# A decoder on one core: the marks of the alignment's first 72 rows made between its forward waves

## What was changed

The compares (`is_le`) are cut at rows 28, 56 and 72; the first three pieces are placed between forward waves, after waves 31, 59 and 75, and GpSimd makes the product, the complement and the difference of those 72 rows. Only rows 72 to 91 go through VectorE and ScalarE as before. Four memsets move to before the first wave.

```diff
+        MARKS = (0, 28, 56, 72)
...
+        def marks_pool(g, own, w0, w1):
+
+            def step_(ins):
+                own(ins)
+                own.wait()
+
+            g.wait_ge(up_made, MARKS.index(w1))
+            diag, up = step[:, w0:w1, 1, 0:LW], step[:, w0:w1, 0, 0:LW]
+            step_(g.tensor_tensor(diag, diag, up, ALU.mult))
+            step_(g.tensor_scalar(left[:, w0:w1, LW:0:-1], up, -1.0, 1.0, ALU.mult, ALU.add))
+            g.tensor_tensor(up, up, diag, ALU.subtract).then_inc(marked, 1)
...
-            for i, (w0, w1) in enumerate(((0, WAVES // 2), (WAVES // 2, WAVES))):
-                a.wait_ge(up_made, i + 1)
-                a.activation(left[:, w0:w1, LW:0:-1], step[:, w0:w1, 0, 0:LW], ACT.Identity, bias=ones[:, 0:1],
-                             scale=-1.0).then_inc(left_made, 1)
+            a.wait_ge(up_made, len(MARKS))
+            a.activation(left[:, MARKS[-1]:, LW:0:-1], step[:, MARKS[-1]:, 0, 0:LW], ACT.Identity, bias=ones[:, 0:1],
+                         scale=-1.0).then_inc(left_made, 1)
...
+            v.memset(left[:, WAVES - 1, 0:1], 0.0).then_inc(edges_made, 1)
+            v.memset(step[:, :, 0, LW:LW + 1], 0.0).then_inc(edges_made, 1)
+            v.memset(step[:, WAVES - 1, 1, LW:LW + 1], 0.0).then_inc(edges_made, 1)
+            v.memset(back4, 0.0).then_inc(edges_made, 1)
             v.wait_ge(skew_loaded, 16 * LAST)
...
-            waves(1, 20)
+            def came_up_to(w1):
+                w0 = MARKS[MARKS.index(w1) - 1] if w1 < WAVES else MARKS[-1]
+                own.wait()
+                v.wait_ge(row_kept, w1)
+                if w0 == 0:
+                    own(v.tensor_tensor(came_up[:, 0], upper, costs[:, 1, 0:LW], ALU.is_le))
+                    w0 = 1
+                v.tensor_tensor(came_up[:, w0:w1], d_skew[:, w0 - 1:w1 - 1, :], costs[:, w0 + 1:w1 + 1, 0:LW],
+                                ALU.is_le).then_inc(up_made, 1)
+
+            waves(1, 8)
+            came_up_to(MARKS[1])
+            waves(8, 15)
+            came_up_to(MARKS[2])
+            waves(15, 19)
+            came_up_to(MARKS[3])
+            waves(19, 20)
             split_dve_total(v, own)
             waves(20, 22)
             split_dve(v, own)
             waves(22, WAVES // 4)
-            v.wait_ge(row_kept, WAVES)
...
-            middle_wave = WAVES // 2
-            for w0, w1 in ((1, middle_wave), (middle_wave, WAVES)):
-                v.tensor_tensor(came_up[:, w0:w1], d_skew[:, w0 - 1:w1 - 1, :], beside[:, w0:w1],
-                                ALU.is_le).then_inc(up_made, 1)
-            v.wait_ge(up_made, 2)
-            own(v.tensor_tensor(came_diag, came_diag, came_up, ALU.mult))
-            own.wait()
-            for i, (w0, w1) in enumerate(((0, middle_wave), (middle_wave, WAVES))):
-                v.wait_ge(left_made, i + 1)
-                own(v.tensor_tensor(came_up[:, w0:w1], came_up[:, w0:w1], came_diag[:, w0:w1], ALU.subtract))
-
-            own(v.memset(left[:, WAVES - 1, 0:1], 0.0))
-            own(v.memset(step[:, :, 0, LW:LW + 1], 0.0))
-            own(v.memset(step[:, WAVES - 1, 1, LW:LW + 1], 0.0))
-            own(v.memset(back4, 0.0))
+
+            came_up_to(WAVES)
+            w0 = MARKS[-1]
+            v.wait_ge(up_made, len(MARKS))
+            own(v.tensor_tensor(came_diag[:, w0:], came_diag[:, w0:], came_up[:, w0:], ALU.mult))
+            own.wait()
+            v.wait_ge(left_made, 1)
+            own(v.tensor_tensor(came_up[:, w0:], came_up[:, w0:], came_diag[:, w0:], ALU.subtract))
+            v.wait_ge(marked, len(MARKS) - 1)
+            v.wait_ge(edges_made, 4)
             own.wait()
...
         def finish_pool(g):
             dtw_pool(g)
+            own = Own(g, pool_marks)
+            for w0, w1 in zip(MARKS[:2], MARKS[1:3]):
+                marks_pool(g, own, w0, w1)
             split_pool(g)
+            marks_pool(g, own, *MARKS[2:])
             experts_setup_pool(g)
```

More of the change, by code:

```diff
@@ L1391, in program @@
         up_made, left_made = k_psum, v_psum
+        edges_made = cx_split
+        marked, pool_marks = cx_kept, cx_turned
+        MARKS = (0, 28, 56, 72)
         dtw_done, path_in = sem("dtw_done"), (sem("path_in"), pv_psum, att_ready, at_psum)
@@ L1579, in dtw_dve @@
             waves(22, WAVES // 4)
-            v.wait_ge(row_kept, WAVES)
-            beside = costs[:, 1:, 0:LW]
+            came_up_to(WAVES)
+            w0 = MARKS[-1]
+            v.wait_ge(up_made, len(MARKS))
+            own(v.tensor_tensor(came_diag[:, w0:], came_diag[:, w0:], came_up[:, w0:], ALU.mult))
             own.wait()
-            own(v.tensor_tensor(came_up[:, 0], upper, beside[:, 0], ALU.is_le))
-            own.wait()
-            middle_wave = WAVES // 2
-            for w0, w1 in ((1, middle_wave), (middle_wave, WAVES)):
-                v.tensor_tensor(came_up[:, w0:w1], d_skew[:, w0 - 1:w1 - 1, :], beside[:, w0:w1],
-                                ALU.is_le).then_inc(up_made, 1)
-            v.wait_ge(up_made, 2)
-            own(v.tensor_tensor(came_diag, came_diag, came_up, ALU.mult))
-            own.wait()
-            for i, (w0, w1) in enumerate(((0, middle_wave), (middle_wave, WAVES))):
-                v.wait_ge(left_made, i + 1)
-                own(v.tensor_tensor(came_up[:, w0:w1], came_up[:, w0:w1], came_diag[:, w0:w1], ALU.subtract))
-            own(v.memset(left[:, WAVES - 1, 0:1], 0.0))
-            own(v.memset(step[:, :, 0, LW:LW + 1], 0.0))
-            own(v.memset(step[:, WAVES - 1, 1, LW:LW + 1], 0.0))
-            own(v.memset(back4, 0.0))
+            v.wait_ge(left_made, 1)
+            own(v.tensor_tensor(came_up[:, w0:], came_up[:, w0:], came_diag[:, w0:], ALU.subtract))
+            v.wait_ge(marked, len(MARKS) - 1)
+            v.wait_ge(edges_made, 4)
             own.wait()
```

## The program it belongs to

```python
def _dtw_cost(D):                      # D: 77 x 1024 distances of one batch entry
    row0 = jnp.cumsum(D[0])
    def row_step(prev_row, d_row):
        first = d_row[0] + prev_row[0]
        def col_step(left, inp):
            d_ij, up, diag = inp
            r = d_ij + jnp.minimum(jnp.minimum(up, left), diag)
            return (r, r)
        ...
def _backtrack(R, T1, T2):
    def step(carry, _):                # from the last cell back to the origin
        ...
        choice = jnp.argmin(jnp.stack([cd, cu, cl]))     # diagonal, up, left
        ni = jnp.where(choice <= 1, i - 1, i)
        nj = jnp.where((choice == 0) | (choice == 2), j - 1, j)
```

## Where the time went without the edit

| what | value |
|---|---|
| median of 3 runs | 3216.59 us (3211.52 to 3217.14) |
| the profiled execution | 3211.83 us, span 3210.1 us |
| busy over the span | PE 87%, DVE 74%, ACT 43%, POOL 20% |
| 2183.0 to 2243.2 us (forward waves) | DVE 56.6 us busy, ACT 36.6, POOL 1.4 |
| 2243.2 to 2259.1 us (marks) | DVE 15.02 us busy, ACT 9.84, PE 1.01, POOL 0 |
| 2259.1 to 2350.0 us (backward waves) | DVE 77.2 us busy, ACT 59.2, PE 54.5, POOL 3.1 |

### Profiler output for the unedited kernel

How to read it: one execution, slowest core, us unless ns; L and a number is a source line. 1 busy time by engine, 2 the same in 40 slices (tenths; PEclk the granted TensorE clock), 3 DMA queues, 4 the chain that set the end, 5 groups by cost and what they waited for, 6 DMA issues and landing times.

```text
span 3210.1 us, 37523 instructions
## 1 busy us (share of the span) xinstructions
PE 2788.0 (87%) x12768; PEld 1626.3 (51%) x12768; DVE 2388.1 (74%) x4871; ACT 1367.0 (43%) x2547; POOL 631.3 (20%) x425
## 2 busy tenths in 40 slices
PE   3668899998899998899996899990579999999998
PEld 2555654455654454764444764440246556466564
DVE  6996788997788997788996784018866676766766
ACT  2744237745327755317752326545721221412314
POOL 2561002341001342001342000001000130400304
PEclk9989899999899999899998899995769999999999
DMA  5010000101000001000103000103010000000000
GB/s 165 1 47 1 1 1 17 26 12 51 1 1 14 24 17 51 1 1 11 27 18 64 2 1 14 25 17 109 9 22 1 1 14 1 14 1 1 14 1 14
DMA packets 57132, 65.11 MB, mean 20 GB/s; under 512 B 27415, under 2 KB 46348, under 8 KB 56306
## 3 DMA queue, kind: packets, MB, share of 16 engines
q1 hardware_dynamic: 56945, 62.75, 7.2%
HBM read 44.53 MB, written 9.19 MB: 17 GB/s over the span
## 4 chain that ended last, share of the span: by engine, by line
PE 54%; DVE 33%; issue 5%; ACT 4%; DMA 2%; POOL 1%; SPq 0%; DVEq 0%; ACTq 0%; POOLq 0%
PE psum L1888 14%; DVE arena L580 6%; PE psum L414 5%; PE psum L1088 4%; PE psum L1948 4%; PE psum L936 3%; PE psum L1202 3%; DVE arena L575 3%; PE psum L1106 3%; PE psum L914 2%; DVE arena L738 2%; PE psum L927 2%; DVE z_both L1615 1%; DVE arena L588 1%; PE psum L1221 1%
## 5 line engine op out<-in xcount | busy, mean ns | idle before, releaser
L1888 PE MATMUL psum<-weights,arena 128*128 128x384 f16 x3072 | 535.0, 329 | 4.9 <-DVE arena L2244 3.9
L414 PE MATMUL psum<-arena,weights 128*128 128x512 f32 (+1 forms) x1024 | 524.2, 594 | 5.0 <-ACT arena L492 5.0
L492 ACT ACTIVATE arena<-psum,minus_scale 128x512 f32<-128x512 f32 x512 | 350.7, 686 | 217.4 <-PE psum L414 215.5
L2247 DVE SCALAR_TENSOR_TENSOR arena<-psum,arena 128x384 f32<-128x384 f32 x480 | 295.8, 616 | 194.4 <-PE psum L1888 184.4
L1888 PEld LDWEIGHTS psum<-weights,arena 128*128 128x128 f16 x3072 | 304.4, 99 | 194.3 <-issue 9.2
L635 POOL TENSOR_TENSOR arena<-arena 128x1024 f32<-128x1024 f32 x96 | 206.2, 2148 | 505.5 <-DVE arena L580 505.1
L257 POOL TENSOR_SCALAR shifted<-mean_var 128x4 f32<-128x4 f32 x40 | 9.8, 245 | 1277.1 <-DVE mean_var L234 1277.1
L2123 POOL TENSOR_TENSOR arena<-arena 128x512 f32<-128x512 f32 x112 | 147.4, 1319 | 510.1 <-ACT arena L2062 499.2
L580 DVE TENSOR_TENSOR_SCAN arena<-weights,arena 128x1026 f32<-128x1026 f32 x96 | 220.4, 2296 | 13.3 <-ACT weights L485 2.4
L414 PEld LDWEIGHTS psum<-arena,weights 128*128 128x128 f32 (+1 forms) x1024 | 166.2, 163 | 99.4 <-ACT arena L492 12.5
L404 PE MATMUL psum<-arena 128*128 128x512 f16 x512 | 194.5, 380 | 4.2 <-DMA arena<-arena 4.2
(11 more groups left out here) (345 smaller groups left out, 5227.9 us busy)
## 6 DMA issues: line engine op xcount, KB each, us to landing
arena<-arena SPq DMA_DIRECT2D x64, 128.0 KB, 2.3
arena<-head_inv SPq DMA_DIRECT2D x32, 256.0 KB, 3.4
weights<-in_qkv SPq DMA_DIRECT2D x2, 3072.0 KB, 15.4
weights<-gate_upT_kept SPq DMA_DIRECT2D x4, 1408.0 KB, 6.0
x_all<-in_x SPq DMA_DIRECT2D x4, 1024.0 KB, 12.3
weights<-in_cWkv SPq DMA_DIRECT2D x4, 1024.0 KB, 10.3
out<-x_all SPq DMA_DIRECT2D x4, 1024.0 KB, 4.4
weights<-downT_kept SPq DMA_DIRECT2D x4, 640.0 KB, 7.0
```

The source lines that it names most:

```text
L414: pe.matmul(psum[0:rows, 3 + turn % 2, :], value_and_ones(kt, hd), expd[:, i % 2, :], start=kt == 0, stop=kt == NT - 1).then_inc(pv2_done, 1)
L492: a.activation(expd[:, i % 2, :], psum[:, i % 3, :], ACT.Exp, bias=minus_scale[:, :], scale=SCALE / QK ** 2).then_inc(exp_done, 1)
L1888: last = pe.matmul(psum[:, n % PROJ_BANKS, 0:W3], zT_parts[:, of_z, c, k * P:(k + 1) * P], w_parts[:, c, e, of_w, :], start=c == 0 and j == 0,
L2247: step_ = v.scalar_tensor_tensor(qkv[:, k, :], src, router_w[:, k, e:e + 1], qkv[:, k, :], ALU.mult, ALU.add)
```

## Timing with the edit

The edit hardly moved the run time (+0.45%).

| what | before | after |
|---|---|---|
| median, 6 runs each | 3216.86 us | 3230.10 us |
| ratio after / before | | 1.0045, 95% interval 1.0034 to 1.0056 |
| the profiled execution, and its span | 3211.83 us, 3210.1 us | 3235.31 us, 3233.6 us |
| first forward scan's start to the last one's end | 69.7 us | 94.9 us |
| last forward scan's end to the first backward scan's start | 16.0 us | 6.1 us |

The kernel became 13.2 us slower. The stretch that the change touches grew by 15.3 us; the profiled execution differs by 23.5 us, because it also started this stretch 9.1 us later (first scan at 2182.47 us instead of 2173.42). Of the change only the four memsets run before that: the last ends at 2181.95, and the first wave then still waits 0.24 us for a DMA transfer, so they do not set its start. In the six profiles of this case the same point lies anywhere between 2169 and 2183 us.

The account below looks back on a forecast made before the run. The prediction took VectorE alone to set the order between forward and backward waves: 10.3 us off behind the last wave, less 5.3 for compares between waves, net 5.0 us faster, giving 3211.6 us, range 3207.0 to 3217.0.

Parts of the forecast that it names:

- The tail behind the last wave: From last forward scan's end to first backward scan: only 20 of 92 rows stay, 5.6 to 5.8 us instead of 15.97.
- The compares between the waves: On VectorE's forward chain: compares of the first 72 rows, 4.9 us, push the last wave back by some 5.3 us.
- the first row's 0.2: On VectorE's chain between forward waves: 0.2 us for the first row, not removed by the change, counted beside the compares.
- GpSimd has the room: During the forward waves: a 28-row group costs GpSimd about 11 us for three operations; it had waited 54.77 us.
- split's power: GpSimd operation 9.8 us before the last scan's end; a group's compare comes 20 waves earlier, the last 16 rows after.
- the route to a slower kernel that the prediction named: GpSimd twice as long on strided bf16 tiles, last group some 8 us late: 3220 us; slower at all given 0.09.

## Review

### Why the prediction was wrong

**The measured cause.** The kernel is 13.2 us slower (3230.1 us against 3216.9) because each of the nine operations that GpSimd runs on the marks during the forward waves stops VectorE for nearly as long as it runs: they last 23.7 us in sum, and VectorE's instructions of the waves are 20.9 us longer. Beside 3215.6 us for the kernel before, the kernel took 3211.9 us with these operations left out, with memsets of nearly the same total length (21.5 us) in their place 3210.9 us, and with the same operations on a tile that no other engine touches 3229.1 us. So it is not GpSimd's being busy, not its writing, and not a shared tile: it is that GpSimd reads SBUF. On VectorE's side what matters is, by the rows though by no run that changed it, that its instructions have two inputs in SBUF: all nine that were held are of that kind. VectorE's minimum, comparison and scan of every wave are all of that kind, and the forward waves are a chain on VectorE alone, so all of the standstill lies on the path.

**The tail behind the last wave: right.** The forecast was 5.6 to 5.8 us instead of 15.97; measured were 6.1 (compare 1.49, complement 1.75, difference 0.85, against 1.4, 1.6 and 0.75). The rates of the long operations of before carried over; the shorter ones took some 0.1 us more each, which makes most of the 0.3 to 0.5 us.

**The compares between the waves: right in kind, a little too dear.** The forecast was 5.3 us more in the forward waves. With GpSimd's work left out they grew by 4.2 us (69.7 to 73.9): the compares themselves took 5.1 us and the first row's 0.2, but they overlap by some 0.1 us each with the instructions ahead of and behind them, so that VectorE's busy time grew by 4.6 us (64.4 to 69.1) and its idle time fell by 0.4.

**The step that failed: "GpSimd has the room".** The prediction was 3211.6 us, 5.0 us faster, from VectorE's own terms alone, and of GpSimd it asked only whether GpSimd would be ready in time. It was: the first two groups of rows took 9.3 us each, against the forecast of 11, and the second was done 14.7 us before GpSimd's 2-element operation for the experts' scales (the prediction's "split's power"); the last group took 5.6 us against 6 to 7, and ended 7.4 us before the last scan's start. The durations were forecast a little long, on the safe side, and so the route to a slower kernel that the prediction named (GpSimd late, holding up the power and the end) was not taken. What was left out, and so put at nothing, was a price for GpSimd's time on VectorE: 23.7 us of its operations, of which 20.9 us came back as longer VectorE instructions. Without that the sum held, as far as it can be resolved: with GpSimd's operations left out the stretch was 5.6 us shorter than before the change, where the prediction had 5.0. The kernel took 3211.9 us and the prediction was 3211.6, but that is beside 3215.6 for the kernel before, a gain of 3.7 us whose interval (ratio 0.9972 to 1.0004) still includes none, and this kernel leaves out work that somebody has to do. With the compares alone moved and all marks made by VectorE and ScalarE it took 3217.3 us. With GpSimd's operations in place, 20.9 us of loss stand against those 5.6 us of gain in the stretch (85.7 to 80.1), which makes the 15.3 us by which it grew.

**What the profile before would have told.** The trace of the kernel before has a stage in which GpSimd's additions run beside VectorE. One line of its code with all its instructions (duration ns as least, median and largest):

```profile
L2289 DVE TENSOR_TENSOR x_all<-x_all,arena x16: 681/770/1172, 2563.0 to 3204.6; 128x512 f32<-128x512 f32 x16
```

And another line of the same stage:

```profile
L2276 DVE SCALAR_TENSOR_TENSOR x_all<-psum,arena,x_all x256: 471/484/489, 2541.7 to 3200.0; 128x256 f32<-128x256 f32 x128
```

And the timeline of both engines there:

```profile
2586.26 8.60 POOL L2123 TENSOR_TENSOR arena<-arena 128x512 f32<-128x512 f32 x6 [0.56 <-ACT arena L2062]
2586.91 1.17 DVE L2289 TENSOR_TENSOR x_all<-x_all,arena 128x512 f32<-128x512 f32 x1
2588.00 2.91 DVE L2276 SCALAR_TENSOR_TENSOR x_all<-psum,arena,x_all 128x256 f32<-128x256 f32 x6
...
2595.96 0.68 DVE L2289 TENSOR_TENSOR x_all<-x_all,arena 128x512 f32<-128x512 f32 x1
```

The addition with both tensors in SBUF takes 0.68 us once GpSimd has stopped and 1.17 us beside it. The one whose first tensor lies in PSUM keeps to 471 to 489 ns over all its 256 instances, GpSimd or not. A spread of 681 to 1172 ns over 16 instances of one shape was the sign to look for. That the second SBUF input is what matters on VectorE's side rests on these rows, and on the kernel after, where a shuffle with one input took its usual 0.15 us under GpSimd's product and the comparison behind it 2.09 us instead of 0.22; no run changed it alone.

The Trainium skill states the rule: "SBUF — State Buffer", section "Who interferes with whom", says that a VectorE instruction with two SBUF inputs contends with a GpSimd instruction that reads SBUF and not with one that only writes it, and that the engine that issues second is blocked until the other's instruction ends. The traces agree on both halves: a 64-element scan took 3.66 us beside a GpSimd operation of 3.62 that reads, and 0.34 us under a memset of 3.09. They show the block in one direction only, VectorE behind GpSimd, and with one exception: under the 0.70 us operation of 2 elements, which reads too, a comparison and a scan kept to 0.22 and 0.34 us.

### What to carry to other kernels

Before work goes to GpSimd beside a VectorE chain, ask two things: whether GpSimd would be done in time, and whether it reads SBUF while VectorE's chain has instructions with two SBUF inputs; if so, nearly its whole duration is added to the chain (20.9 of 23.7 us here, for operations of 1.4 to 3.6 us), and at GpSimd's 2.0 ns an element (3.62 us for 1792) against VectorE's 0.56 (3.32 us for 5888) the move loses. By the same rows it would fit beside VectorE instructions that take one tensor from PSUM, or where VectorE is idle; neither was tried here. In the profile, look at the largest duration of a fixed shape, not at the mean: an instruction that stands still counts as busy.

### What the hardware showed that was not expected

- Between two GpSimd operations that follow each other within 0.1 us, VectorE got through only the held instruction and at most a shuffle and a comparison, or one scan, more, and was held again by the next: nine operations, nine standstills.
- GpSimd's product of 1792 elements took 3.62 and 3.57 us in the marks' tile and 3.62 us twice on the spare tile, 2.0 ns an element, against 2.1 ns (2148 ns for 1024) of its long operations in the kernel before. Whether it would be faster with VectorE idle, no run shows.
- A complement written to every second bf16 element took GpSimd 2.21 us for 1792 elements, and 1.71 us written densely.
